# Layer 0 experts in blocks of 256 rows instead of 512

## Chip, cores and metric

The kernel is one program on one core of a Trainium2 chip. The metric is the device time of one launch in microseconds. The kernel before took 2081.01 us (median of 3 runs, 2080.31 to 2081.31).

## What is computed

Two transformer layers over x of 4 x 1024 rows with 256 columns, each a modulated attention-like part and a modulated mixture of experts. The change is in layer 0's experts, and in a table that layer 1's first part reads:

```python
# layer 0: 8 experts, 2 of them per row, hidden width 512
probs = jax.nn.sigmoid(logits); scores, indices = jax.lax.top_k(probs, 2)
g = silu(einsum('th,ehi->tei', xf, gate_w)); u = einsum('th,ehi->tei', xf, up_w)
combined = einsum('tei,eih,te->th', g * u, down_w, w)     # w: the two scores, 0 elsewhere
# layer 1: powers of a complex number per column, over 1024 positions
prog = jnp.power(ph[None, :], jnp.arange(length)[:, None])
```

The kernel computes only the two experts chosen per row: 4096 x 2 = 8192 pairs of row and expert.

## The kernel before

Routing (`dense_and_router`) sends each row twice into a buffer in DRAM, `slots0`, sorted by expert. `block_table` then cuts each expert's rows into blocks of `BLK0` rows, the last one padded with zero rows, and writes for every block its expert and its first slot. As the counts are known only on the chip, the number of blocks is fixed at the most that can be needed: `NB0` = (8192 + 8 x 511) // 512 = 23.

`gated_blocks` runs over these blocks. All five engines have their own program, written out by hand, and meet at semaphores; `sweep` makes a hardware loop of two blocks a pass and leaves the last ones unrolled. A block n has its own set of weights, even where its neighbour is of the same expert: 3072 fp32 numbers a partition (gate, up and down).

Every product is done in three passes on a split of fp32 into a rounded part and a remainder (`PASSES`): high x high, high x low, low x high. So each operand is made twice: ScalarE writes the rounded part, and VectorE or GpSimd subtracts it from the original.

For block n:

- SP loads the rows of block n+1 (`load_rows`), the weights of block n+2 (`load_weights`, into one of two staging buffers), then waits for the results of block n and stores them.
- ScalarE (L1983 on) does for each of four chunks f of the hidden width: silu of the gate result (L1999), the rounded copy of the chunk before, a = silu x up, into aT (L1995), and behind the first and the second chunk the rounded copy of the weights of block n+1 (`round_weights`, L1987: 2048 columns, then 1024). That copy waits until the down products of block n-1, which used the same weight buffer, are done. At the end it copies hT of block n+1 (L1982).
- GpSimd subtracts, in two pieces as well, to get the remainder of the weights of block n+1 (L1924). When both are done, TensorE may begin block n+1.
- VectorE multiplies a = up x silu (L2037), subtracts for the remainder of aT (L2031; for chunk 0 behind the multiplication of chunk 1, and so on), then the remainder of hT of block n+1 (L2020), a step of the rotation table (`table_chunk`: four L1187 and four L1191 instructions that turn `CHUNK` columns of powers into the next `CHUNK`), and last copies the results out of PSUM (L2048).
- TensorE does 4 x 12 gate and up products on 512 columns (L1958), the transposes of block n+1's rows (L1944), and 4 groups of 12 down products (L1969), each group when aT of its chunk is complete. The gate and up products of chunk f wait for the multiplication of chunk f-2.

The results of a block take two PSUM banks (`dd[0]`, `dd[1]`), each with two tiles of 128 rows by 256 columns.

The powers table starts with `first_powers`, short VectorE steps at the end of the routing stage, and has `CHUNKS` = 22 pieces of 48.

Two other places depend on `BLK0`: zero rows behind each expert's last one (two DMAs an expert of `BLK0`/2 rows, L1303) and the zeroed spare slots (`SPARE0` x `BLK0` rows).

Of the kernel before, what the change touches and what calls it, by code (L numbers as in the profile page):

```python
# [12 lines left out]
F32 = mybir.dt.float32  # L13
# [22 lines left out]
ROUND = 1.5 * 2.0 ** 23  # L36
E = 8
FF0, FF1 = 512, 1024
BLK0 = 512
NB0 = (2 * TOK + E * (BLK0 - 1)) // BLK0  # L40
STRIDE0 = TOK + BLK0
SPARE0 = NB0 - 2 * TOK // BLK0
# [5 lines left out]
STATS_STEPS = 19  # L48
RING = 6
SET0_LOADED = (48, 48 + 32)  # L50
CHUNK = 48
CHUNKS = -(-SEQ // CHUNK)
PHASOR_ENDS = (11, 25, 36, 54, 62)
PHASOR_STEPS = PHASOR_ENDS[-1]
POWER_STEPS = 140
CHUNK_STEPS = 4 * KD
ZERO = 512
DROP = 1 << 20
# [1085 lines left out]
def first_powers(dve, env):  # L1144

    rot0, step_c, tmp, scratch, tab = (env[k] for k in ("rot0", "step_c", "tmp", "scratch", "tab"))
    n = counter(PHASOR_STEPS)
    t = [tmp[:, i] for i in range(8)]
    c, s = t[2], t[3]

    def tt(out, in0, in1, op):
        dve.tensor_tensor(out, in0, in1, op).then_inc(tab, 1)
        dve.wait_ge(tab, n())

    dve.memset(rot0[:, 0, :, 0:1], 1.0).then_inc(tab, 1)
    dve.memset(rot0[:, 1, :, 0:1], 0.0).then_inc(tab, 1)
    dve.wait_ge(tab, n(2))
    m = 1
    while m < CHUNK:
        w = min(m, CHUNK - m)  # L1160
        rotate(dve, lambda i, k: rot0[:, i, k, 0:w], lambda i, k: rot0[:, i, k, m:m + w], c, s, scratch, w, tab, n)
        if w < m:
            tt(t[0], c, step_c[:, 0], ALU.mult)
            tt(t[1], s, step_c[:, 1], ALU.mult)
            tt(t[4], c, step_c[:, 1], ALU.mult)
            tt(t[5], s, step_c[:, 0], ALU.mult)
            tt(step_c[:, 0], t[0], t[1], ALU.subtract)
            tt(step_c[:, 1], t[4], t[5], ALU.add)
            break
        if m == CHUNK % 32:  # L1170
            dve.tensor_copy(step_c[:, 0], c).then_inc(tab, 1)
            dve.tensor_copy(step_c[:, 1], s).then_inc(tab, 1)
            dve.wait_ge(tab, n(2))
# [661 lines left out]
def gated_blocks(nc, A, env):  # L1835

    with ExitStack() as st:
# [9 lines left out]
        WIN = 2 * KD * FF  # L1847
        WOUT = FK * D
        N_W = 3
        FREE = 4  # L1850
        staging, w_part = env["staging"], env["w_part"]
        rows = sb("rows", [P, 2, TPG, D])
# [4 lines left out]
        ysb = sb("ysb", [P, 2, TPG, D])  # L1857
# [29 lines left out]
        @block.sync  # L1887
        def _(sp):
            def load_weights(v, buf):

                load_set(sp, A, env, 0, v, buf, w_loaded[buf], lambda: sp.wait_ge(w_ready, v + 1))

            def load_rows(n, s):
                at = sp.value_load(env["first_slot"][0:1, bass.ds(n, 1)], min_val=0,
                                   max_val=E * STRIDE0 + (SPARE0 - 1) * BLK0)
                sp.wait_ge(rows_used, n + 1)
                sp.dma_start(rows[:, s % 2], src[bass.ds(at, BLK), :].rearrange("(t p) d -> p t d", p=P)
                             ).then_inc(rows_loaded[s % 2], 16)
            sp.sem_inc(w_loaded[0], 16 * N_W)
            load_rows(0, 0)  # L1900
            load_weights(1, 1)

            def body(n, i, s):
                if not last(n):
                    load_rows(n + 1, s + 1)
                v = next_set(n, 2)
                if v is not None:
                    load_weights(v, s)
                sp.wait_ge(dd_done, 2 * n + 2 + 2)
                sp.dma_start(dst[bass.ds(n * BLK, BLK), :].rearrange("(t p) d -> p t d", p=P), ysb[:, s]  # L1910
                             ).then_inc(y_stored[s], 16)
# [22 lines left out]
        @block.tensor  # L1934
        def _(pe):
            pe.sem_inc(dd_ready, FREE)
            pe.sem_inc(rows_used, 2)

            def transposes(n, i, s):
                pe.wait_ge(hT_done, n * KD + KD)  # L1940
                pe.wait_ge(rows_loaded[s], 16 * (i + 1))
                for t in range(TPG):
                    for j in range(KD):
                        m = pe.transpose(tp[j][:, t * P:(t + 1) * P], rows[:, s, t, j * P:(j + 1) * P], ident[:, :])  # L1944
                m.then_inc(rows_used, 1)
            transposes(0, 0, 0)

            def body(n, i, s):
                w = w_part[s]
                pe.wait_ge(w_ready, n + 1 + 2)  # L1950
                pe.wait_ge(hT_done, n * KD + 2 * KD)
                for f in range(FK):
                    pe.wait_ge(a_ready, n * FK + f + 1)
                    for m, to in enumerate((gp, upp)):
                        for k in range(KD):
                            c = (m * KD + k) * FF + f * P
                            for q, (pw, ph) in enumerate(PASSES):
                                mm = pe.matmul(to[f % 2][:, :], w[:, pw, c:c + P], hT[:, ph, k, :],  # L1958
                                               start=k == 0 and q == 0, stop=k == KD - 1 and q == 2)
                    mm.then_inc(gu_ready, 1)  # L1960
                if not last(n):
                    transposes(n + 1, i + s, 1 - s)
                for u in range(2):
                    pe.wait_ge(dd_done, 2 * n + u + 1)
                for k in range(FK):
                    pe.wait_ge(a_done, n * FK + k + 1)
                    for t in range(TPG):
                        for q, (pa, pw) in enumerate(PASSES):
                            mm = pe.matmul(dd[t // 2][:, (t % 2) * D:(t % 2 + 1) * D], aT[:, pa, k, t * P:(t + 1) * P],  # L1969
                                           w[:, pw, WIN + k * D:WIN + (k + 1) * D],  # L1970
                                           start=t % 2 == 0 and k == 0 and q == 0, stop=k == FK - 1 and q == 2,
                                           skip_group_check=True)
                        if k == FK - 1 and t % 2 == 1:
                            mm.then_inc(dd_ready, 1)
            sweep(pe, body)

        @block.scalar
        def _(act):
            def copy_hT(n):
                act.wait_ge(rows_used, n + 1 + 2)  # L1980
                for j in range(KD):
                    act.activation(hT[:, 0, j, :], tp[j][:, :], ACT.Copy).then_inc(hT_hi, 1)  # L1982

            def round_weights(q, v, par, loads):
                act.wait_ge(w_loaded[par], 16 * N_W * loads)
                act.wait_ge(dd_ready, 2 * (v - 1) + FREE)
                act.activation(w_part[par][:, 0, PIECES[q]], staging[par][:, PIECES[q]], ACT.Copy).then_inc(w_hi, 1)  # L1987
            act.sem_inc(w_hi, 2)
            round_set0(act, env, 0)
# [2 lines left out]
            def body(n, i, s):  # L1992
# [3 lines left out]
                v = next_set(n, 1)  # L1996
                for f in range(FK):
                    act.wait_ge(gu_ready, n * FK + f + 1)
                    act.activation(silu[:, f % 2], gp[f % 2][:, :], ACT.Silu).then_inc(silu_ready, 1)  # L1999
# [10 lines left out]
        def _(dve):  # L2010
# [16 lines left out]
            def body(n, i, s):  # L2027
# [939 lines left out]
```

## Time and profile before

| what | us |
|---|---|
| median of 3 runs | 2081.01 |
| profiled execution | 2080.4 |
| its span, first to last instruction | 2078.6 |
| expert stage of layer 0, first to last matmul | 744.6 to 1156.4 |
| VectorE busy in the span | 1288.8 |
| TensorE busy in the span | 1596.1 |

The page cuts the span in 40 slices of 52 us; the stage is slices 15 to 22. A digit is the busy share in tenths, and PEclk the granted TensorE clock in tenths of 2.4 GHz:

```
PE   5989798955999279999999414442399999999870
DVE  4767676774675757777777679995234334343465
ACT  2675757561433145454544124332245344453320
POOL 4002020001144634433334577445211100111246
PEclk8979898986988679999999755555699999999985
```

Times in the rows below are microseconds from the span's start. In a timeline a row is one instruction or several alike; "idle before" is how long its engine had had nothing, and what ended that.

### The profile page before, as it was taken

Reading aid. Unit: us, or ns where it says so; the run is one execution under the profiler, and the core shown is the slowest. Engines: PE = TensorE matmul, PEld = TensorE weight load, DVE = VectorE, ACT = ScalarE, POOL = GpSimd, SP = SyncE. Lnnn points to the kernel's source line nnn. Section 1 sums busy time; section 2 is a strip of 40 time slices with the busy share of each in tenths; the row PEclk is TensorE's granted clock in tenths of the full one; section 3 lists DMA queues with packets and bytes.
Section 4 is the critical chain, followed back from the end, with each engine's and each line's share of the span. In section 5 each row is a group of like instructions: output and inputs, shape, how many; then the busy total and the mean of one; then the engine's idle time right before and its main releaser. Section 6 shows DMA issues by size and latency. Waiting matters only on the chain. (4 is left out here: it accounts for less than half of the span.)

```text
span 2078.6 us, 26496 instructions
## 1 busy us (share of the span) xinstructions
PE 1596.1 (77%) x8864; PEld 1258.6 (61%) x8864; DVE 1288.8 (62%) x2648; ACT 871.7 (42%) x1501; POOL 648.1 (31%) x426
## 2 busy tenths in 40 slices
PE   5989798955999279999999414442399999999870
PEld 2434353513888268888888213332398999999870
DVE  4767676774675757777777679995234334343465
ACT  2675757561433145454544124332245344453320
POOL 4002020001144634433334577445211100111246
PEclk8979898986988679999999755555699999999985
DMA  8400000000011544444443411002212232122225
GB/s 300 170 1 2 0 0 0 1 1 31 1 41 41 187 137 151 151 141 143 138 147 118 145 55 51 24 33 73 93 39 88 75 91 74 37 88 75 77 70 164
DMA packets 116797, 169.27 MB, mean 81 GB/s; under 512 B 9960, under 2 KB 84584, under 8 KB 116592
## 3 DMA queue, kind: packets, MB, share of 16 engines
q1 hardware_dynamic: 104432, 134.75, 19.8%
q0 software_dynamic: 12288, 33.57, 5.0%
q8 instruction: 39, 0.64, 0.1%
q14 instruction: 38, 0.31, 0.0%
HBM read 106.10 MB, written 62.18 MB: 81 GB/s over the span
## 5 line engine op out<-in xcount | busy, mean ns | idle before, releaser
L2170 PE MATMUL ex_gp<-ex_hT,w_part 128*128 128x432 f32 x1152 | 249.9, 372 | 27.6 <-DVE ex_aT L2276 25.0
L2170 PEld LDWEIGHTS ex_gp<-ex_hT,w_part 128*128 128x128 f32 x1152 | 222.6, 196 | 43.4 <-DVE ex_aT L2276 30.9
L2199 PE MATMUL ex_yp<-ex_aT,w_part 128*128 128x432 f32 x1152 | 231.4, 359 | 0.0
L2228 ACT ACTIVATE ex_gp<-ex_gp 128x432 f32<-128x432 f32 x192 | 99.7, 519 | 297.2 <-PE ex_gp L2170 297.2
L2199 PEld LDWEIGHTS ex_yp<-ex_aT,w_part 128*128 128x128 f32 x1152 | 214.7, 188 | 8.8
L2276 DVE TENSOR_TENSOR ex_aT<-ex_gp,ex_aT 128x432 fp32r<-128x432 f32 x192 | 114.1, 606 | 135.2 <-ACT ex_aT L2232 135.2
L2136 POOL TENSOR_TENSOR w_part<-staging_all,w_part 128x2048 fp32r<-128x2048 f32 x14 | 63.8, 4574 | 378.1 <-ACT w_part L2224 378.1
L2031 DVE TENSOR_TENSOR ex_aT<-ex_a,ex_aT 128x512 fp32r<-128x512 f32 x92 | 160.1, 1740 | 2.3
L1969 PE MATMUL ex_dd<-ex_w_part,ex_aT 128*128 128x256 f32 x1104 | 143.5, 286 | 1.5
L1958 PE MATMUL ex_gp<-ex_hT,ex_w_part 128*128 128x512 f32 x552 | 142.1, 393 | 2.1 <-DVE ex_hT L2020 2.1
L1958 PE MATMUL ex_up<-ex_hT,ex_w_part 128*128 128x512 f32 x552 | 140.6, 390 | 0.0
L1969 PEld LDWEIGHTS ex_dd<-ex_w_part,ex_aT 128*128 128x128 f32 x1104 | 135.0, 191 | 6.1 <-DVE ex_aT L2031 6.0
L2037 DVE TENSOR_TENSOR ex_a<-ex_up,ex_silu 128x512 f32<-128x512 f32 x92 | 63.6, 692 | 101.4 <-ACT ex_silu L1999 96.8
L2284 DVE COPY ex_yT<-ex_yp 128x432 f32<-128x432 f32 x48 | 29.2, 608 | 154.0 <-PE ex_yp L2199 154.0
L1999 ACT ACTIVATE ex_silu<-ex_gp 128x512 f32<-128x512 f32 x92 | 55.2, 600 | 164.5 <-PE ex_up L1958 164.5
L1924 POOL TENSOR_TENSOR ex_w_part<-ex_staging,ex_w_part 128x2048 fp32r<-128x2048 f32 (+1 forms) x22 | 81.6, 3728 | 127.7 <-ACT ex_w_part L1987 127.7
L1924 POOL TENSOR_TENSOR ex_w_part<-staging_all,ex_w_part 128x2048 fp32r<-128x2048 f32 (+1 forms) x22 | 81.6, 3736 | 114.9 <-ACT ex_w_part L1987 114.9
L1958 PEld LDWEIGHTS ex_up<-ex_hT,ex_w_part 128*128 128x128 f32 x552 | 104.1, 189 | 21.8
L1958 PEld LDWEIGHTS ex_gp<-ex_hT,ex_w_part 128*128 128x128 f32 x552 | 102.9, 190 | 22.9 <-issue 2.5
L526 POOL TENSOR_TENSOR at_oT<-at_sums,at_den 128x512 f32<-128x512 f32 x16 | 20.9, 1308 | 303.5 <-DVE at_den L982 303.5
L2232 ACT ACTIVATE ex_aT<-ex_gp 128x432 fp32r<-128x432 f32 x192 | 99.1, 531 | 0.0
L2302 POOL DMA_INDIRECT ring<-y,get x64 | 65.8, 1028 | 91.8 <-DMA y<-ex_ysb 37.2
(362 smaller groups left out, 3286.6 us busy)
## 6 DMA issues: line engine op xcount, KB each, us to landing
slots<-zero SPq DMA_DIRECT2D x70, 256.0 KB, 4.0
staging_all<-L_ffn_w SPq DMA_DIRECT2D x16, 1024.0 KB, 9.5
ex_rows<-slots SPq DMA_DIRECT2D x23, 512.0 KB, 3.9
y<-ex_ysb SPq DMA_DIRECT2D x23, 512.0 KB, 3.0
ex_rows<-slots SPq DMA_DIRECT2D x24, 432.0 KB
y<-ex_ysb SPq DMA_DIRECT2D x24, 432.0 KB
staging_all<-L_ffn_gate_w SPq DMA_DIRECT2D x12, 512.0 KB, 4.8
staging_all<-L_ffn_up_w SPq DMA_DIRECT2D x12, 512.0 KB, 5.8
```

Source lines behind the costliest of these rows:

```text
L1924: i = pool.tensor_tensor(w_part[par][:, 1, c], staging[par][:, c], w_part[par][:, 0, c].bitcast(F32), ALU.subtract)
L1958: mm = pe.matmul(to[f % 2][:, :], w[:, pw, c:c + P], hT[:, ph, k, :], start=k == 0 and q == 0, stop=k == KD - 1 and q == 2)
L1969: mm = pe.matmul(dd[t // 2][:, (t % 2) * D:(t % 2 + 1) * D], aT[:, pa, k, t * P:(t + 1) * P], w[:, pw, WIN + k * D:WIN + (k + 1) * D], sta ...
L2031: dve.tensor_tensor(aT[:, 1, f, :], a[:, f % 2], aT[:, 0, f, :].bitcast(F32), ALU.subtract).then_inc(a_done, 1)
L2037: dve.tensor_tensor(a[:, f % 2], upp[f % 2][:, :], silu[:, f % 2], ALU.mult).then_inc(a_ready, 1)
L2136: i = pool.tensor_tensor(w_part[par][:, 1, c], staging[:, c], w_part[par][:, 0, c].bitcast(F32), ALU.subtract)
L2170: mm = pe.matmul(gp[f % NA][:, 0:BLK], w_part[s // NB1 % 2][:, pw, c:c + P], hT[:, ph, k, :], start=k == 0 and q == 0, stop=k == KD - 1 an ...
L2199: mm = pe.matmul(yp[j][:, 0:BLK], w[:, pw, c:c + P], aT[:, pa, k, :], start=k == 0 and q == 0, stop=k == FK - 1 and q == 2)
L2228: act.activation(gp[f % NA][:, 0:BLK], gp[f % NA][:, 0:BLK], ACT.Silu).then_inc(a_ready, 1)
L2232: act.activation(aT[:, 0, f, :], gp[f % NA][:, 0:BLK], ACT.Copy).then_inc(a_hi, 1)
L2276: dve.tensor_tensor(aT[:, 1, f, :], gp[f % NA][:, 0:BLK], aT[:, 0, f, :].bitcast(F32), ALU.subtract).then_inc(a_done, 1)
L2302: pool.indirect_dma_start(env["ring"][:, k % RING, :], None, y, bass.IndirectOffsetOnAxis(ap=env["get"][:, c, t:t + 1], axis=0)).then_inc( ...
```

## The change

`BLK0` goes from 512 to 256, so `NB0` becomes (8192 + 8 x 255) // 256 = 39. All tiles of a block are half as long. The four 128-row tiles of results become two, which fit one PSUM bank: `dd[s]` belongs to the blocks of one parity, with one semaphore step a block instead of two (`FREE` 4 to 2). Weights and their split stay as they were per block. `CHUNK` goes from 48 to 32, a power of two, so that `first_powers` needs no special case, and `CHUNKS` becomes 32; VectorE's loop covers the first 30 blocks, the other 9 are unrolled.

```diff
-BLK0 = 512
+BLK0 = 256
-CHUNK = 48
+CHUNK = 32
-POWER_STEPS = 140
+POWER_STEPS = 126
...
-        FREE = 4
+        FREE = 2
+        TILES = BLK // P
...
-                sp.wait_ge(dd_done, 2 * n + 2 + 2)
+                sp.wait_ge(dd_done, n + 1 + 2)
...
-                for t in range(TPG):
+                for t in range(TILES):
...
-                                mm = pe.matmul(to[f % 2][:, :], w[:, pw, c:c + P], hT[:, ph, k, :],
+                                mm = pe.matmul(to[f % 2][:, 0:BLK], w[:, pw, c:c + P], hT[:, ph, k, :],
...
-                for u in range(2):
-                    pe.wait_ge(dd_done, 2 * n + u + 1)
+                pe.wait_ge(dd_done, n + 1)
...
-                            mm = pe.matmul(dd[t // 2][:, (t % 2) * D:(t % 2 + 1) * D], aT[:, pa, k, t * P:(t + 1) * P],
+                            mm = pe.matmul(dd[s][:, t * D:(t + 1) * D], aT[:, pa, k, t * P:(t + 1) * P],
...
-                act.wait_ge(dd_ready, 2 * (v - 1) + FREE)
+                act.wait_ge(dd_ready, v - 1 + FREE)
...
-                for u in range(2):
-                    dve.wait_ge(dd_ready, 2 * n + u + 1 + FREE)
-                    dve.tensor_copy(ysb[:, s, 2 * u:2 * u + 2, :], dd[u][:, :].rearrange("p (t d) -> p t d", d=D)
-                                    ).then_inc(dd_done, 1)
-            sweep(dve, body)
+                dve.wait_ge(dd_ready, n + 1 + FREE)
+                dve.tensor_copy(ysb[:, s], dd[s][:, :].rearrange("p (t d) -> p t d", d=D)).then_inc(dd_done, 1)
+            with dve.Fori(0, (CHUNKS - 1) // 2) as i:
+                for s in range(2):
+                    body(i * 2 + s, i, s)
+            for n in range(CHUNKS - 1 - (CHUNKS - 1) % 2, NBLK):
+                body(n, n // 2, n % 2)
```

## Rows read from the trace of the kernel before

**Rows 1.** Windows view: length; busy us of PE, PEld, DVE, ACT, POOL; clock; DMA share.

```profile
744.60:1156.40 411.80, 410.15 (x2384) 360.32 (x2384) 301.43 (x443) 199.14 (x282) 163.20 (x44) 1.00 0.41 137
```

**Rows 2.** Timeline of one block: start, duration, engine, line, what, idle before.

```profile
907.23 1.55 PE L1958 MATMUL ex_gp<-ex_hT,ex_w_part 128*128 128x512 f32 x6
...
910.17 0.60 ACT L1999 ACTIVATE ex_silu<-ex_gp 128x512 f32<-128x512 f32 x1 [4.98 <-PE ex_up L1958]
...
910.67 1.91 ACT L1987 ACTIVATE ex_w_part<-staging_all 128x2048 fp32r<-128x2048 f32 x1
...
912.65 7.43 POOL L1924 TENSOR_TENSOR ex_w_part<-staging_all,ex_w_part 128x2048 fp32r<-128x2048 f32 x2 [10.45 <-ACT ex_w_part L1987]
...
914.13 3.70 DVE L2031 TENSOR_TENSOR ex_aT<-ex_a,ex_aT 128x512 fp32r<-128x512 f32 x1
...
918.54 2.08 DVE L2031 TENSOR_TENSOR ex_aT<-ex_a,ex_aT 128x512 fp32r<-128x512 f32 x1
...
918.93 6.33 PE L1969 MATMUL ex_dd<-ex_w_part,ex_aT 128*128 128x256 f32 x48
...
921.34 1.47 DVE L2031 TENSOR_TENSOR ex_aT<-ex_a,ex_aT 128x512 fp32r<-128x512 f32 x2
...
923.93 0.70 DVE L1187 TENSOR_SCALAR scratch<-rot_all,step_c 128x48 f32 x4
...
925.09 1.09 PE L1958 MATMUL ex_gp<-ex_hT,ex_w_part 128*128 128x512 f32 x4
```

**Rows 3.** Groups by line and shape in the stage: busy us, mean ns, idle before.

```profile
L1924 POOL TENSOR_TENSOR ex_w_part<-ex_staging,ex_w_part 128x2048 fp32r<-128x2048 f32 x11 | 50.7, 4611 | 127.7 <-ACT ex_w_part L1987 127.7
L1924 POOL TENSOR_TENSOR ex_w_part<-ex_staging,ex_w_part 128x1024 fp32r<-128x1024 f32 x11 | 31.3, 2846 | 0.0
...
L1987 ACT ACTIVATE ex_w_part<-ex_staging 128x2048 fp32r<-128x2048 f32 x11 | 21.0, 1909 | 0.0
...
L1987 ACT ACTIVATE ex_w_part<-ex_staging 128x1024 fp32r<-128x1024 f32 x11 | 11.6, 1050 | 0.0
```

**Rows 4.** Lines of a later stage with 256 columns: duration ns min/median/max.

```profile
L2676 DVE TENSOR_TENSOR md_s<-md_s,modb x32: 405/418/425, 1172.4 to 1347.2; 128x256 f32<-128x256 f32 x32
L2567 ACT ACTIVATE md_s<-md_y,weight x32: 491/502/508, 1169.5 to 1339.5; 128x256 f32<-128x256 f32 x32
```

**Rows 5.** Timeline of TensorE in the dense stage and at the experts' start.

```profile
607.72 2.32 PE L1426 MATMUL dn_dd<-dn_w_part,dn_aT 128*128 128x256 f32 x18
...
614.54 2.39 PE L1426 MATMUL dn_dd<-dn_w_part,dn_aT 128*128 128x256 f32 x12 [2.58 <-DVE dn_aT L1704]
...
661.88 2.02 PE L1426 MATMUL dn_dd<-dn_w_part,dn_aT 128*128 128x256 f32 x12 [2.63 <-DVE dn_aT L1704]
...
744.61 2.92 PE L1958 MATMUL ex_gp<-ex_hT,ex_w_part 128*128 128x512 f32 x6 [2.09 <-DVE ex_hT L2020]
...
747.33 2.02 PE L1958 MATMUL ex_up<-ex_hT,ex_w_part 128*128 128x512 f32 x6
```

**Rows 6.** Windows of the dense stage; third number from the end is the granted clock.

```profile
607.70:614.50 6.80, 4.03 (x32) 3.62 (x30) 6.36 (x13) 3.80 (x9) 5.32 (x5) 1.00 0.21 77
617.00:625.30 8.30, 8.30 (x28) 7.20 (x28) 5.06 (x10) 0.00 (x0) 2.36 (x2) 0.50 0.00 0
```

**Rows 7.** Timeline of SP in the block of rows 2.

```profile
910.41 0.38 SPq L1897 DMA_DIRECT2D ex_rows<-slots  x1
...
912.96 0.42 SPq L1818 DMA_DIRECT2D ex_staging<-L_ffn_down_w  x1
```

**Rows 8.** DMA view of the stage: issues by line, KB, median us to landing.

```profile
ex_rows<-slots SPq DMA_DIRECT2D x21, 512.0 KB, 3.9
...
staging_all<-L_ffn_down_w SPq DMA_DIRECT2D x10, 512.0 KB, 6.7
```

**Rows 9.** Timeline of SP and GpSimd ahead of the stage.

```profile
699.20 15.07 SPq L1303 DMA_DIRECT2D slots<-zero  x16
...
727.69 0.97 POOL L1334 DMA_INDIRECT slots<-dn_hall,put  x1 [0.30 <-issue]
```

More of the change, by code:

```diff
@@ L1159, in first_powers @@
     while m < CHUNK:
[L1160 to L1173, printed above, removed]
+        rotate(dve, lambda i, k: rot0[:, i, k, 0:m], lambda i, k: rot0[:, i, k, m:2 * m], c, s, scratch, m, tab, n)
         tt(t[0], c, c, ALU.mult)
@@ L1179, in first_powers @@
         m *= 2
+    dve.tensor_copy(step_c[:, 0], c).then_inc(tab, 1)
+    dve.tensor_copy(step_c[:, 1], s).then_inc(tab, 1)
+    dve.wait_ge(tab, n(2))
     assert n(0) == POWER_STEPS, n(0)
@@ L1849, in gated_blocks @@
         N_W = 3
-        FREE = 4
+        FREE = 2
+        TILES = BLK // P
         staging, w_part = env["staging"], env["w_part"]
-        rows = sb("rows", [P, 2, TPG, D])
+        rows = sb("rows", [P, 2, TILES, D])
         hT = sb("hT", [P, 2, KD, BLK], F32R)
@@ L1856, in gated_blocks @@
         aT = sb("aT", [P, 2, FK, BLK], F32R)
-        ysb = sb("ysb", [P, 2, TPG, D])
+        ysb = sb("ysb", [P, 2, TILES, D])
         tp = [bank(f"tp{i}") for i in range(KD)]
@@ L1962, in body @@
                     transposes(n + 1, i + s, 1 - s)
-                for u in range(2):
-                    pe.wait_ge(dd_done, 2 * n + u + 1)
+                pe.wait_ge(dd_done, n + 1)
                 for k in range(FK):
                     pe.wait_ge(a_done, n * FK + k + 1)
-                    for t in range(TPG):
+                    for t in range(TILES):
                         for q, (pa, pw) in enumerate(PASSES):
-                            mm = pe.matmul(dd[t // 2][:, (t % 2) * D:(t % 2 + 1) * D], aT[:, pa, k, t * P:(t + 1) * P],
+                            mm = pe.matmul(dd[s][:, t * D:(t + 1) * D], aT[:, pa, k, t * P:(t + 1) * P],
                                            w[:, pw, WIN + k * D:WIN + (k + 1) * D],
-                                           start=t % 2 == 0 and k == 0 and q == 0, stop=k == FK - 1 and q == 2,
+                                           start=t == 0 and k == 0 and q == 0, stop=k == FK - 1 and q == 2,
                                            skip_group_check=True)
-                        if k == FK - 1 and t % 2 == 1:
-                            mm.then_inc(dd_ready, 1)
+                mm.then_inc(dd_ready, 1)
             sweep(pe, body)
@@ L1981, in copy_hT @@
                 for j in range(KD):
-                    act.activation(hT[:, 0, j, :], tp[j][:, :], ACT.Copy).then_inc(hT_hi, 1)
+                    act.activation(hT[:, 0, j, :], tp[j][:, 0:BLK], ACT.Copy).then_inc(hT_hi, 1)
             def round_weights(q, v, par, loads):
                 act.wait_ge(w_loaded[par], 16 * N_W * loads)
-                act.wait_ge(dd_ready, 2 * (v - 1) + FREE)
+                act.wait_ge(dd_ready, v - 1 + FREE)
                 act.activation(w_part[par][:, 0, PIECES[q]], staging[par][:, PIECES[q]], ACT.Copy).then_inc(w_hi, 1)
@@ L1998, in body @@
                     act.wait_ge(gu_ready, n * FK + f + 1)
-                    act.activation(silu[:, f % 2], gp[f % 2][:, :], ACT.Silu).then_inc(silu_ready, 1)
+                    act.activation(silu[:, f % 2], gp[f % 2][:, 0:BLK], ACT.Silu).then_inc(silu_ready, 1)
                     if f > 0:
@@ L2019, in rest_of_hT @@
                     dve.wait_ge(hT_hi, n * KD + j + 1)
-                    dve.tensor_tensor(hT[:, 1, j, :], tp[j][:, :], hT[:, 0, j, :].bitcast(F32), ALU.subtract
+                    dve.tensor_tensor(hT[:, 1, j, :], tp[j][:, 0:BLK], hT[:, 0, j, :].bitcast(F32), ALU.subtract
                                       ).then_inc(hT_done, 1)
@@ L2036, in body @@
                         dve.wait_ge(a_done, n * FK + f - 1)
-                    dve.tensor_tensor(a[:, f % 2], upp[f % 2][:, :], silu[:, f % 2], ALU.mult).then_inc(a_ready, 1)
+                    dve.tensor_tensor(a[:, f % 2], upp[f % 2][:, 0:BLK], silu[:, f % 2], ALU.mult).then_inc(a_ready, 1)
                     if f > 0:
```

## The prediction

> **What bounds the kernel now.** I read the page's slices first, then the windows of the expert stage, then its timeline, and last what each waiting instruction waits for. The stage runs from 744.6 to 1156.4 us: 411.8 us for 23 blocks, 17.9 us a block. In it TensorE is busy 410.15 us at the full granted clock; VectorE has 301 us, ScalarE 199 us and GpSimd 163 us, the DMA engines 0.41 of their time [rows 1]. So PE sets the time today, and all else fits beneath it. The question is what fits beneath a shorter block.
>
> The timeline of one block [rows 2] shows a second chain that today just fits. With t counted from the block's first matmul (907.23): the first gate/up group ends, silu starts at 2.94; behind it in ScalarE's order stands the rounding of the *next* block's weights (3.44, 1.91 us long); when that ends, GpSimd begins its two subtractions (5.42, together 7.43 us, to 12.85). While they run, VectorE's subtraction for aT, which reads two SBUF tensors as GpSimd's does, does not run: queued at 6.90 it ends at 10.60 (3.70 us; two undisturbed ones, at 921.34, take 1.47); the next one is held to 13.39, 0.54 after GpSimd's end. The last pair ends at 15.58, and PE, which began its down products at 11.70, reaches the next block at 17.86. PE waits almost nowhere, but the chain ends only 2.3 us ahead of it, and 7.4 us of it is GpSimd work on weights, whose size has nothing to do with the block's rows.
>
> **PE's own work.** A block goes from 48 matmuls of 512 columns, 48 of 256 and 8 transposes to 48 + 24 of 256 columns and 4 transposes. 18 back-to-back 256-column matmuls took 2.32 us, the last some 0.28 us long in itself: (2.32 - 0.28)/17 = 0.12 us each [rows 5]. The 4 transposes, of 128 columns, take no more than that each. So 72 x 0.12 + 0.5 = 9.1 us a block, 39 x 9.1 = 354 us against 411.8: 58 us less PE work, if PE stays the bound.
>
> **Weights.** Rounding, splitting and loading are per block: 38 times instead of 22, at unchanged size. GpSimd pays 4.61 + 2.85 us, ScalarE 1.91 + 1.05 us [rows 3]. GpSimd's 7.4 us can't start earlier than in the block before, because the buffer is that of the block two before, and the rounding waits for that one's down products and stands behind silu. So the chain is rewritten with halved operands and whole weights.
>
> Prices: VectorE on 128x256 takes 0.42 us [rows 4]. ScalarE's two pieces of 2048 and 1024 differ by 0.86 us, 0.84 ns an element [rows 3]; 256 elements less bring silu and the copies from 0.60 to 0.39 (the 256-wide ScalarE row, another form, has 0.50 [rows 4]; with it the block is 0.1 to 0.2 us longer).
>
> The new block, full clock, t from its first matmul: group 0 ends 1.44, silu 1.64 to 2.03, rounding of piece one 1.93 to 3.84 (it starts before silu has drained, as today), GpSimd piece one 3.9 to 8.5. Silu 1, the copy of a 0 and rounding of piece two follow on ScalarE to about 5.3. VectorE's aT subtraction 0 is queued at 4.5 and held; it ends 0.3 after GpSimd, 8.8. GpSimd's second piece runs on to 11.1 (2.31 and 0.28 of waiting for VectorE). VectorE multiplies a 2 (to 9.25), then subtraction 1 is held to 11.1 and ends at 11.4; a 3 at 11.85, subtractions 2 and 3 at 12.2 and 12.75. PE: its 48 gate/up products and 4 transposes are done by 6.5; then it waits. Down group k=0 8.9 to 9.6, wait, k=1 from 11.45, k=2, k=3 to 13.7. The remainder of hT for the next block is ready at 13.5, its weights at 11.2. The block takes **13.7 us**, with PE idle about 2.3 us ahead of k=0 and 1.8 us ahead of k=1. (The same steps with today's durations give 15.5 for the last subtraction; the trace has 15.58.)
>
> The Trainium skill, page "SBUF — State Buffer", section "SBUF: two separate sides", calls the port pair of VectorE and GpSimd an exclusive lock held for the whole instruction, not a shared bandwidth. The held subtractions [rows 2] agree; were it shared, rival C below would hold.
>
> **The clock.** This new idling has its price. In the dense stage PE waited 2.58 us ahead of 614.54, and again 2.63 us ahead of 661.88 [rows 5]; the granted clock was 1.00 before the first wait and 0.50 (1.2 GHz) from 617.0 to 625.3 behind it [rows 6]. A busy PE gets 2.4 GHz back: this stage begins at 1.2 GHz and has a mean of 1.00 [rows 1, 5]. Here two waits that sum to 4 us stand close together in every block. At 1.2 GHz a 512-column matmul took (747.33 - 744.61)/6 = 0.453 us [rows 5]; half, 0.227 us, is my estimate for 256 columns. What of PE is on the path: down groups 1 to 3 (18 x 0.107 = 1.9 us more) and group 0 of the next block (12 x 0.107 = 1.3 us more); all other PE work lies beneath GpSimd's. So a block lies between 13.7 (clock held) and 16.9 us. I take 15.9: the down groups come right after the waits and are counted whole, of group 0 a quarter, since PE is then busy and the clock comes back.
>
> The Trainium skill, "TensorE: Matmul & The Clock Gate", section "HAM oscillation — how this bites in real kernels", describes kernels that wait in every round of their loop and lose the full clock in every round. By that rule taken whole each block would pay both terms, 16.9 us, which is rival E; with the clock held it would be 13.7, rival B.
>
> **What is hidden.** Loads: 2.0 MB a block instead of 2.5. Today SP issues the rows at t = 3.2 and the last part of the weights at 5.7 [rows 7], behind VectorE's result copy, which comes no later in the new block. That part lands 6.7 us after issue [rows 8], at t = 12.4, and is needed at t = 2 of the next block, 15.7 at the earliest. The rows take 3.9 us [rows 8] and land at about 7.1, while PE waits anyway; 1.5 us later and k=0 would be late. VectorE's result copy (one instead of two) and the table steps (31 of 32 columns instead of 21 of 48, eight instructions each, four of which took 0.70 at 48 columns [rows 2]) stand behind the hT remainder, in time in which VectorE would wait for PE or for the next silu: free, and 1.4 us a block at most if that cover went. Entry to the stage: the 16 zero fills, now of half the size, are issued by 714.3; GpSimd's row of sends, untouched, goes on to the one at 727.69 [rows 9] and ends it. VectorE's fewer short steps and the block table, now 39 columns wide, lie beneath those sends. Half the rows of block 0 bring the first matmul perhaps 1.5 us forward (an estimate: half the transposes and half of hT in front of it). Code after the stage reads the same y rows.
>
> **Sum.** 38 blocks x 15.9 + 10 for the last (nothing to split) = 614, less 411.8, less 1.5 = +201 us. The profiled execution took 2080.4 us (span 2078.6 and 1.8 around it), 0.6 below the median. Forecast: 2281 us.
>
> **Rivals.**
> A, the forecast: 2281, own range 2260 to 2300. 64%.
> B, the clock holds through waits of 2 us: 38 x 13.7 + 10 - 413.3 = +117, 2198. For it: neither single wait is as long as 2.58 us. Against it: there are two of them with under 1 us of work between. 13%; 4% more for times between A and B.
> C, GpSimd and VectorE only slow each other: the subtractions are early, and the block ends when its successor's weights are there, 11.2 us: 38 x 11.2 + 10 - 413.3 = +22, 2103. Against: subtractions of 3.70 and 2.08 us. 4%.
> D, the other side: PE remains the bound, 354 + 2 - 413.3 = -57, 2023. It decides where GpSimd's work ends within PE's 9.1 us, that is where it takes under 5.2 us from t = 3.9; its rows have 7.4. That would also be so if the split ran a block further ahead, which the rounding's wait forbids. 3%.
> E, the clock does not come back in the next block: both PE terms whole, 16.9, 2319; with 1.2 GHz throughout, PE alone needs 72 x 0.227 + 1 = 17.3 us, 2338. 12%.
>
> **Range and chances.** 2190 to 2320 takes in A, B and the upper bound of a block (16.9, 2319), and leaves C, D and the rest of E outside. No change (within 0.2%, 4 us, about what a measurement can tell) has 1%, faster 3%, slower 96%.
>
> **What would show it.** In the profile after: GpSimd's pairs still 7.4 us, each starting some 4 us into a block; period 15 to 17 us; VectorE's aT subtractions with two long ones per block (about 4.3 and 2.1 us); new PE idle ahead of the down products, released by VectorE; the granted clock of the stage near 0.8 instead of 1.00. I would be wrong if PE were still over 95% busy at full clock, if the subtractions took 0.42 us throughout, or if rows or weights ended PE's waits.

## The result, and the profile after

The kernel with 39 blocks takes **2262.9 us** (median of 4 runs, 2260.1 to 2264.5) against 2080.7 beside it: 1.088 times the time, interval 1.087 to 1.090, 182 us longer. The forecast was 2281, +201. The profiled execution took 2260.05 us, 179.65 more than that of before, and this is where they lie: the expert stage of layer 0 lasts from 738.30 to 1332.52 us, 594.2 us instead of 411.8 (+182.4); it is entered 6.3 us earlier; and what follows it takes 925.8 us instead of 922.3, code that is the same in both.

The page's slices of after (tenths busy, tenths of the granted clock; the stage is slices 14 to 24):

```profile
PE   5898989659991777777777752444249999999970
...
DVE  4776766756765677777776668999524333333455
...
POOL 4020200010435344444444447754511111110246
PEclk8999998869895788888888875555569999999985
```

Where PE stood at 9 in the stage it stands at 7, and the clock at 8 instead of 9 or more. No engine is busy all the time any more; that is the look of a chain of waits. The windows view of after says the same in numbers (the columns of [rows 1]: length, busy time of PE, PEld, DVE, ACT, POOL, granted clock, DMA share):

```profile
738.30:1332.50 594.20, 453.04 (x2960) 429.32 (x2960) 419.87 (x675) 254.75 (x481) 268.66 (x76) 0.83 0.40 132
908.50:917.30 8.80, 6.56 (x53) 6.12 (x53) 5.74 (x5) 4.67 (x8) 4.96 (x2) 1.00 0.62 206
918.20:924.90 6.70, 5.24 (x25) 5.15 (x25) 5.26 (x15) 2.24 (x4) 1.21 (x1) 0.50 0.01 4
```

and of the block ahead, whose last 18 matmuls run from 904.87 to the next block at 908.44:

```profile
904.50:907.80 3.30, 2.93 (x13) 2.94 (x14) 3.05 (x13) 0.96 (x3) 0.02 (x1) 0.50 0.00 0
907.90:908.40 0.50, 0.50 (x6) 0.50 (x6) 0.24 (x2) 0.00 (x0) 0.00 (x0) 1.00 0.00 0
```

PE is idle for 594.2 - 453.0 = 141 us of the stage, where it was idle for 1.7. It is busy 43 us longer than before although its work became smaller, since part of it runs at 1.2 GHz. The clock falls to 0.50 at the down products of every block but the last; in every other block it stays there into the next block (to 925.0), in the others it is back half a microsecond ahead of the next block's first product (907.9). The waits of after in the stage, longest sums of PE (engine, line, waited for: us in total, times, longest):

```profile
PE ex_dd L1959 <- DVE ex_aT L2020: 136.4, 76, 2.2
PEld ex_dd L1959 <- issue: 88.9, 38, 2.4
PEld ex_dd L1959 <- DVE ex_aT L2020: 63.5, 38, 1.7
```

Of PE's 141 idle us 136.4 lie in 76 waits, two in each of 38 blocks, ahead of the down products (line 1959) and ended by VectorE's subtraction for aT (line 2020). The page's groups show that line, and GpSimd's two buffers:

```profile
L2020 DVE TENSOR_TENSOR ex_aT<-ex_a,ex_aT 128x256 fp32r<-128x256 f32 x156 | 273.6, 1754 | 5.9 <-ACT ex_aT L1984 3.2
...
L1915 POOL TENSOR_TENSOR ex_w_part<-ex_staging,ex_w_part 128x2048 fp32r<-128x2048 f32 (+1 forms) x38 | 134.3, 3554 | 177.4 <-ACT ex_w_part L1976 177.4
...
L1915 POOL TENSOR_TENSOR ex_w_part<-staging_all,ex_w_part 128x2048 fp32r<-128x2048 f32 (+1 forms) x38 | 134.4, 3557 | 148.7 <-ACT ex_w_part L1976 148.7
```

VectorE does half the elements per instruction and still needs 1.75 us for a mean one: 156 of them sum to 273.6 us. An undisturbed one takes 0.42. How that comes about is seen in the timeline of one block of after (its answer to [rows 2]; t counts from 908.44):

```profile
908.44 0.88 PE L1949 MATMUL ex_gp<-ex_hT,ex_w_part 128*128 128x256 f32 x6
...
910.08 0.39 ACT L1988 ACTIVATE ex_silu<-ex_gp 128x256 f32<-128x256 f32 x1 [3.74 <-PE ex_up L1949]
910.36 1.90 ACT L1976 ACTIVATE ex_w_part<-staging_all 128x2048 fp32r<-128x2048 f32 x1
...
912.34 7.07 POOL L1915 TENSOR_TENSOR ex_w_part<-staging_all,ex_w_part 128x2048 fp32r<-128x2048 f32 x2 [7.82 <-ACT ex_w_part L1976]
...
912.91 4.27 DVE L2020 TENSOR_TENSOR ex_aT<-ex_a,ex_aT 128x256 fp32r<-128x256 f32 x1
...
917.28 0.42 DVE L2026 TENSOR_TENSOR ex_a<-ex_up,ex_silu 128x256 f32<-128x256 f32 x1
...
917.33 0.96 PE L1959 MATMUL ex_dd<-ex_w_part,ex_aT 128*128 128x256 f32 x6 [2.14 <-DVE ex_aT L2020]
917.63 2.07 DVE L2020 TENSOR_TENSOR ex_aT<-ex_a,ex_aT 128x256 fp32r<-128x256 f32 x1
...
919.75 4.21 PE L1959 MATMUL ex_dd<-ex_w_part,ex_aT 128*128 128x256 f32 x18 [1.46 <-DVE ex_aT L2020]
...
920.71 0.42 DVE L2020 TENSOR_TENSOR ex_aT<-ex_a,ex_aT 128x256 fp32r<-128x256 f32 x1 [0.15 <-ACT ex_aT L1984]
...
923.75 1.42 PE L1949 MATMUL ex_gp<-ex_hT,ex_w_part 128*128 128x256 f32 x6
```

The silu ends 2 us into the block, the rounding of the next block's weights stands behind it, GpSimd starts at t = 3.90, and VectorE's first subtraction is held until GpSimd changes from its first instruction to its second, its second one until GpSimd is done (919.41). PE waits 2.14 and 1.46 us. The last 18 matmuls, at half clock, take 4.00 us to the next block. Blocks alternate between 15.31 and some 15.4 us; the mean over 38 is 15.39. In the longer ones, whose group 0 starts at half clock, everything behind it comes 0.5 us later and the last 18 matmuls take 3.57 us to the next block.

### The profile page after: what moved, and what is told of

Its sections match the earlier page's. It is cut to its first block and busy times, and to the rows that moved or that the text cites. A ratio compares the mean times of both kernels' runs of the same rounds, so it can differ in the third digit from the quotient of the medians.

```text
span 2258.3 us, 29022 instructions
## 1 busy us (share of the span) xinstructions
PE 1639.5 (73%) x9436; PEld 1331.2 (59%) x9436; DVE 1406.2 (62%) x2867; ACT 927.0 (41%) x1701; POOL 751.3 (33%) x458
## 5 line engine op out<-in xcount | busy, mean ns | idle before, releaser
L1959 PE MATMUL ex_dd<-ex_w_part,ex_aT 128*128 128x256 f32 x936 | 190.6, 377 | 136.4 <-DVE ex_aT L2020 136.4
L2020 DVE TENSOR_TENSOR ex_aT<-ex_a,ex_aT 128x256 fp32r<-128x256 f32 x156 | 273.6, 1754 | 5.9 <-ACT ex_aT L1984 3.2
L1959 PEld LDWEIGHTS ex_dd<-ex_w_part,ex_aT 128*128 128x128 f32 x936 | 174.0, 280 | 152.4 <-issue 88.9
L1915 POOL TENSOR_TENSOR ex_w_part<-ex_staging,ex_w_part 128x2048 fp32r<-128x2048 f32 (+1 forms) x38 | 134.3, 3554 | 177.4 <-ACT ex_w_part L1976 177.4
L1915 POOL TENSOR_TENSOR ex_w_part<-staging_all,ex_w_part 128x2048 fp32r<-128x2048 f32 (+1 forms) x38 | 134.4, 3557 | 148.7 <-ACT ex_w_part L1976 148.7
L1949 PE MATMUL ex_gp<-ex_hT,ex_w_part 128*128 128x256 f32 x936 | 153.0, 304 | 7.2 <-DVE ex_hT L2009 2.4
L2026 DVE TENSOR_TENSOR ex_a<-ex_up,ex_silu 128x256 f32<-128x256 f32 x156 | 66.2, 424 | 130.1 <-ACT ex_silu L1988 121.8
L1949 PE MATMUL ex_up<-ex_hT,ex_w_part 128*128 128x256 f32 x936 | 138.7, 285 | 0.0
L1984 ACT ACTIVATE ex_aT<-ex_a 128x256 fp32r<-128x256 f32 x156 | 65.3, 419 | 176.9 <-DVE ex_a L2026 176.9
L1988 ACT ACTIVATE ex_silu<-ex_gp 128x256 f32<-128x256 f32 x156 | 59.4, 381 | 161.0 <-PE ex_up L1949 161.0
```

The costliest lines, as they stand in the source:

```text
L1915: i = pool.tensor_tensor(w_part[par][:, 1, c], staging[par][:, c], w_part[par][:, 0, c].bitcast(F32), ALU.subtract)
L1949: mm = pe.matmul(to[f % 2][:, 0:BLK], w[:, pw, c:c + P], hT[:, ph, k, :], start=k == 0 and q == 0, stop=k == KD - 1 and q == 2)
L1959: mm = pe.matmul(dd[s][:, t * D:(t + 1) * D], aT[:, pa, k, t * P:(t + 1) * P], w[:, pw, WIN + k * D:WIN + (k + 1) * D], start=t == 0 and k ...
L1984: act.activation(aT[:, 0, f, :], a[:, f % 2], ACT.Copy).then_inc(a_hi, 1)
L2020: dve.tensor_tensor(aT[:, 1, f, :], a[:, f % 2], aT[:, 0, f, :].bitcast(F32), ALU.subtract).then_inc(a_done, 1)
L2026: dve.tensor_tensor(a[:, f % 2], upp[f % 2][:, 0:BLK], silu[:, f % 2], ALU.mult).then_inc(a_ready, 1)
```

## Experiments

Stage and period are read from each trace: from the first gate/up product to the end of the last down product, and the mean distance of two blocks' first products. The clock is the granted one of the stage. "Before" is the kernel before beside the same runs. e1 to e4 were run once each, as was "before" beside them; where "before" was run 16 times (beside e5, e6, r2, r3) its times lie between 2075.7 and 2083.3.

| kernel | us | before | stage, us | period, us | clock |
|---|---|---|---|---|---|
| after | 2262.9 | 2080.7 | 594.2 | 15.39 | 0.83 |
| e1: thin subtractions | 2041.7 | 2076.4 | 380.0 | 9.76 | 0.99 |
| e2: six pieces | 2175.2 | 2076.4 | 514.3 | 13.26 | 0.90 |
| e3: rounding first | 2155.1 | 2076.4 | 485.5 | 12.54 | 0.96 |
| e4: spare matmuls | 2192.2 | 2076.4 | 534.7 | 13.84 | 0.99 |
| e5: table of 48 | 2261.9 | 2079.6 | 594.3 | 15.39 | 0.83 |
| e6: before, thin | 2072.3 | 2079.6 | 404.5 | 17.62 | 1.00 |
| r2: GpSimd early | 2070.3 | 2079.6 | 403.4 | 10.38 | 0.99 |
| r3: VectorE takes a third | 2053.8 | 2079.6 | 392.3 | 10.09 | 0.99 |
| e7: before, r3's edits | 2074.4 | 2077.3 | 404.6 | 17.63 | 1.00 |

The theory: GpSimd's two long instructions hold VectorE's subtractions (13.8 us a block, with PE waiting twice), and the clock that those waits cost adds the rest. The rivals left after the result: the time could be in GpSimd's amount of work rather than in the holding; in the order on ScalarE alone; in the clock alone; or in the other half of the change, the rotation table.

**e1, GpSimd's subtractions cut to their first 64 columns.**

```diff
                 for q, c in enumerate(PIECES):
+                    c = slice(c.start, c.start + 64)
                     pool.wait_ge(w_hi, 2 * v + q + 1)
...
```

(The lines left out fill the second weight buffer's remainder once, ahead of the loop. In each set of weights the remainder of the other 2944 columns is left out.)

> The changed kernel, with GpSimd's two subtractions per block cut from 2048 and 1024 columns to 64 each (the remainder of the weights is left out, all else is as in the changed kernel). Theory: GpSimd's 7.1 us per block, and the VectorE subtractions that it holds up, set the block's 15.4 us. Then the block falls to PE's own work, 9.1 to 10.1 us (beyond 9.3 the weight loads may end last), the two PE waits go and the stage's clock is back at 1.00: 2263 - 38 x 5.3..6.3 = 2024 to 2062 us. Rival 'more blocks cost more by themselves' (loads, semaphores, SP's issues, fixed costs per instruction): the block stays near 15 us, 2250 to 2263.

2041.7 us: 221 less than after, and 35 less than before. A timeline of e1, one block:

```profile
871.42 0.32 POOL L1917 TENSOR_TENSOR ex_w_part<-staging_all,ex_w_part 128x64 fp32r<-128x64 f32 x1 [8.19 <-ACT ex_w_part L1982]
...
871.99 0.41 DVE L2026 TENSOR_TENSOR ex_aT<-ex_a,ex_aT 128x256 fp32r<-128x256 f32 x1
...
872.12 0.98 PE L1955 MATMUL ex_gp<-ex_hT,ex_w_part 128*128 128x256 f32 x6 [0.64 <-DVE ex_a L2032]
...
874.01 3.12 PE L1965 MATMUL ex_dd<-ex_w_part,ex_aT 128*128 128x256 f32 x24
```

With GpSimd out of the way every subtraction takes 0.42 us, and the 24 down products run as one row with no wait and at full clock. The whole loss, the clock's part with it, hangs on GpSimd. This run is also what rival D would have looked like: PE's own work as the bound. The windows view of its stage:

```profile
738.50:1118.45 379.95, 367.54 (x2960) 357.82 (x2960) 217.65 (x675) 252.72 (x481) 30.57 (x77) 0.99 0.63 207
```

A block takes 9.76 us rather than 9.1, since PE is busy 367.5 us, 9.4 a block, and the other 12.4 us are waits, most of them in the gate/up part like the 0.64 us shown here.

**e2, the same GpSimd work in six instructions.**

```diff
-                    i = pool.tensor_tensor(w_part[par][:, 1, c], staging[par][:, c],
-                                           w_part[par][:, 0, c].bitcast(F32), ALU.subtract)
+                    for at in range(c.start, c.stop, 512):
+                        p = slice(at, at + 512)
+                        i = pool.tensor_tensor(w_part[par][:, 1, p], staging[par][:, p],
+                                               w_part[par][:, 0, p].bitcast(F32), ALU.subtract)
```

> The changed kernel, with GpSimd's two subtractions cut into six of 512 columns: the same work, in smaller instructions. Theory (a VectorE instruction on two SBUF tensors waits until the GpSimd instruction that runs has ended): no subtraction for aT is held for more than about 1.5 us, they are done by t = 9, and the block is then set by the weights, ready at 3.9 + 7.1 + 4 x 0.3 = 12.2 us; with some loss to the clock 12.3 to 13.6: 2263 - 38 x 1.8..3.1 = 2145 to 2195 us. Rival 'only the amount of GpSimd work counts, not the size of its instructions' (ports shared, or the weights late anyway): 2255 to 2270.

2175.2 us, 88 less than after. A timeline of e2, one block:

```profile
879.64 8.23 POOL L1917 TENSOR_TENSOR ex_w_part<-ex_staging,ex_w_part 128x512 fp32r<-128x512 f32 x6 [5.50 <-ACT ex_w_part L1978]
...
880.21 1.00 DVE L2022 TENSOR_TENSOR ex_aT<-ex_a,ex_aT 128x256 fp32r<-128x256 f32 x1
...
881.74 0.91 DVE L2022 TENSOR_TENSOR ex_aT<-ex_a,ex_aT 128x256 fp32r<-128x256 f32 x1
...
883.09 2.42 DVE L2022 TENSOR_TENSOR ex_aT<-ex_a,ex_aT 128x256 fp32r<-128x256 f32 x2
...
885.43 0.74 DVE L2011 TENSOR_TENSOR ex_hT<-ex_tp,ex_hT 128x256 fp32r<-128x256 f32 x2
...
886.10 2.10 DVE L1177 TENSOR_SCALAR scratch<-rot_all,step_c 128x32 f32 x4
...
888.10 1.22 PE L1951 MATMUL ex_gp<-ex_hT,ex_w_part 128*128 128x256 f32 x4 [1.55 <-POOL ex_w_part L1917]
```

GpSimd is busy *longer* here, 8.23 us instead of 7.07, and the kernel is 4% faster: the price is not the amount of GpSimd's work but that a VectorE instruction waits out the whole GpSimd instruction that it meets. The subtractions fall from 4.27 and 2.07 us to about 1, and the clock of the stage is 0.90 instead of 0.83. What is late next is the weights: GpSimd ends at 887.87 and the next block's first product waits 1.55 us for it.

The Trainium skill, "SBUF — State Buffer", section "SBUF: two separate sides", says that whichever of the two starts first gets the shared port pair for its whole instruction. This run agrees: only the length of an instruction was changed, and the held subtractions shrank with it.

**e3, the weights' rounding ahead of silu 0.**

```diff
+                if v is not None:
+                    round_weights(0, v, 1 - s, i + s + 1)
...
-                    if f < 2 and v is not None:
-                        round_weights(f, v, 1 - s, i + s + 1)
+                    if f == 1 and v is not None:
+                        round_weights(1, v, 1 - s, i + s + 1)
```

> The changed kernel, with ScalarE's rounding of the first 2048 weight columns moved ahead of the first silu of the block. Theory (the path runs silu 0, rounding, GpSimd, held subtractions, down products): GpSimd starts at t = 2.1 instead of 3.9 and everything behind it comes 1.8 us earlier: 2263 - 38 x 1.8 = 2195 us, 2185 to 2210. If ScalarE's rounding is not on the path: 2263, or up to 12 us more, since silu 0 then comes 0.3 us later.

2155.1 us, 108 less than after and 30 below the expected range. A timeline of e3, one block (first product at 871.09):

```profile
870.61 1.28 ACT L1976 ACT_TABLE_LOAD   x1 [0.44 <-DMA ex_staging<-L_ffn_down_w]
...
871.90 1.92 ACT L1976 ACTIVATE ex_w_part<-ex_staging 128x2048 fp32r<-128x2048 f32 x1
...
873.83 1.28 ACT L1990 ACT_TABLE_LOAD   x1
873.89 7.08 POOL L1915 TENSOR_TENSOR ex_w_part<-ex_staging,ex_w_part 128x2048 fp32r<-128x2048 f32 x2 [5.54 <-ACT ex_w_part L1976]
...
875.13 0.66 ACT L1990 ACTIVATE ex_silu<-ex_gp 128x256 f32<-128x256 f32 x2
...
876.02 0.98 PE L1949 MATMUL ex_gp<-ex_hT,ex_w_part 128*128 128x256 f32 x6 [1.89 <-DVE ex_a L2028]
...
881.32 2.56 PE L1959 MATMUL ex_dd<-ex_w_part,ex_aT 128*128 128x256 f32 x18 [1.01 <-DVE ex_aT L2022]
```

GpSimd starts at t = 2.80, only 1.1 us earlier than in after: ScalarE loads a table ahead of the rounding and another ahead of silu 0 (1.28 us each), and the weights' landing holds the first. These two loads come once in a pass of two blocks. In the block ahead (first product at 859.04) the same rounding and silu run without one; so the new order alone doesn't call for them in every block, and there GpSimd starts at t = 2.19:

```profile
861.23 7.12 POOL L1915 TENSOR_TENSOR ex_w_part<-staging_all,ex_w_part 128x2048 fp32r<-128x2048 f32 x2 [4.91 <-ACT ex_w_part L1976]
...
868.69 2.56 PE L1959 MATMUL ex_dd<-ex_w_part,ex_aT 128*128 128x256 f32 x18 [1.47 <-DVE ex_aT L2022]
```

The last 18 matmuls begin at t = 10.23 and 9.65 in these two blocks; over the blocks of the stage it is 9.86 in the mean, 1.55 earlier than the 11.41 of e4 below, which has the order of after at full clock. So the schedule gave less than the 1.8 expected, and yet the gain was larger, since those 18 take 2.39 us to the next block (883.71) instead of 4.00. The clock came back with them (0.96 in the stage): in the block shown first PE's waits are 1.89 us among the gate/up products and 1.01 us ahead of k=1, shorter together and further apart than in after. Of the 15.39 - 12.54 = 2.85 us of the mean period, 1.55 are the clock's whole part in after, which e4 measures, and the other 1.30 are the earlier start, less what a clock of 0.96 still costs.

The Trainium skill, "ScalarE: Activation LUTs", section "What ACT_TABLE_LOAD costs", gives some 1.28 us for such a load and another 1.38 of draining; the first agrees, the second doesn't show here: the load at 873.83 begins 0.01 us after the rounding ends, and two silus follow it at 875.13, 0.02 us after its end.

**e4, spare matmuls in PE's waits** (17 ahead of k=0 and 12 ahead of k=1, into the other bank, whose result the next block overwrites; the wait for that bank's copy moves with them).

```diff
-                pe.wait_ge(dd_done, n + 1)
+                pe.wait_ge(dd_done, n + 2)
+
+                def spare(count):
+                    for _ in range(count):
+                        pe.matmul(dd[1 - s][:, 0:BLK], w[:, 0, 0:P], w[:, 0, 0:BLK], start=True, stop=True)
...
+                    if k < 2 and not last(n):
+                        spare((17, 12)[k])
```

> The changed kernel, with 17 spare matmuls of 256 columns on PE ahead of down group 0 and 12 ahead of group 1 (2.0 and 1.4 us of work in waits of 2.15 and 1.47 us); their results are overwritten. It takes PE's idle time away and leaves every wait and dependency. Theory that two of the block's 15.4 us are the granted clock: the clock of the stage is 0.95 or more, the block 13.5 to 13.8, 2263 - 38 x 1.6..1.9 = 2191 to 2202 us, although PE has 38 x 29 matmuls more. Rival 'the clock follows the waits but the time is GpSimd's and VectorE's alone': 2255 to 2275.

2192.2 us, 71 less than after, by adding 29 matmuls to each of 38 blocks. A timeline of e4, one block (first product at 877.85):

```profile
881.75 7.13 POOL L1915 TENSOR_TENSOR ex_w_part<-ex_staging,ex_w_part 128x2048 fp32r<-128x2048 f32 x2 [6.63 <-ACT ex_w_part L1982]
...
882.32 4.30 DVE L2026 TENSOR_TENSOR ex_aT<-ex_a,ex_aT 128x256 fp32r<-128x256 f32 x1
...
884.89 2.28 PE L1958 MATMUL ex_dd<-ex_w_part 128*128 128x256 f32 x17
...
887.08 2.10 DVE L2026 TENSOR_TENSOR ex_aT<-ex_a,ex_aT 128x256 fp32r<-128x256 f32 x1
...
889.23 2.55 PE L1965 MATMUL ex_dd<-ex_w_part,ex_aT 128*128 128x256 f32 x18
```

GpSimd starts at the same t = 3.90 as in after, the holds are the same 4.3 and 2.1 us, the last 18 matmuls start at t = 11.38 (after: 11.31). All that differs is the clock, 0.99, and with it those 18, 2.38 us to the next block (891.61) instead of 4.00, and group 0 in every other block. So the two terms of the sum are measured apart: **13.84 us with the holds at full clock, 15.39 - 13.84 = 1.55 us by the clock**, 59 us over 38 blocks. The clock alone isn't the loss: with it given back the kernel is still 116 us slower than before.

**e5, the table's chunk back to 48.**

```diff
-CHUNK = 32
+CHUNK = 48
```

(and the special case in `first_powers` with it)

> The changed kernel with one part undone: the rotation table in steps of 48 columns again (first_powers with its special case, 22 pieces). Theory (the table steps stand in VectorE's idle time behind the remainder of hT): no difference, 2258 to 2268 us. Rival 'the 10 more table steps are on the path': 14 us less, about 2249.

2261.9 us, ratio 1.088 (1.085 to 1.090) to before, as after. The stage has the same length to 0.1 us. The table's part of the change costs and brings nothing that these runs can tell.

**e6, e1's cut in the kernel before.** The same line in the 512-row kernel:

> The kernel before (blocks of 512), with GpSimd's subtractions cut to 64 columns each as in the first experiment (the remainder of the weights is left out). Theory: the same chain lies beneath PE there, so it is worth only the 0.28 us a block that PE waits ahead of a down group: 2070 to 2081 us. Rival 'the chain costs the kernel before as well': 2040 or less.

2072.3 us, ratio 0.9965 (0.9953 to 0.9977): 7 us, where the same cut brought 221 in after. That is the prediction's "second chain that today just fits": at 17.9 us a block the holds cost 0.33 us of the period, at 9.4 us of PE work (e1) they set the period.

**r2 and r3, a remedy.** In r2 the weights are rounded in pieces of 1024, one behind each of silu 0 to 2, and subtracted by GpSimd in pieces of 512; the gate/up and the down columns have semaphores of their own, so that a block starts without its down weights; rows and weights are loaded ahead of the store. These edits were not tried apart. In r3 VectorE makes the remainder of the 1024 down columns, behind its hT remainder:

```diff
+        down_ready = sem("down_ready")
...
-        PIECES = (slice(0, WIN), slice(WIN, WIN + WOUT))
+        PIECES = tuple(slice(at, at + 1024) for at in range(0, WIN + WOUT, 1024))
...
-                for q, c in enumerate(PIECES):
+                for q, c in enumerate(PIECES[:2]):
+                    pool.wait_ge(w_hi, 3 * (v - 1) + 2 + q + 1)
+                    for at in range(c.start, c.stop, 512):
...
+                pe.wait_ge(down_ready, n + 1 + 2)
...
+                    down = PIECES[2]
+                    dve.wait_ge(w_hi, 3 * n + 2 + 3)
+                    dve.tensor_tensor(w_part[1 - s][:, 1, down], staging[1 - s][:, down],
+                                      w_part[1 - s][:, 0, down].bitcast(F32), ALU.subtract).then_inc(down_ready, 1)
```

> Blocks of 256 with the chain taken off the path: weights rounded and subtracted in smaller pieces (1024 and 512 columns), TensorE waits for the gate and up part ahead of its first product and for the down part only ahead of the down products, and SP issues the loads of rows and weights ahead of the store that would hold them back. Theory: GpSimd starts at t = 3.0, no subtraction for aT is held over 1.5 us, gate and up weights are ready near t = 9, PE's 9.1 us are the bound again: block 9.5 to 10.8, stage 371 to 420, 2081 - 412 - 6 + 371..420 = 2034 to 2083 us; at or below the kernel before. If instead the sum of GpSimd's 7.1 us and VectorE's share of the port sets the pace: 11 to 12 us a block, 2090 to 2130.

> As the kernel above, but VectorE makes the remainder of the 1024 down columns (some 1.2 us) behind that of hT, so that GpSimd has 4.6 us a block. Theory: block 9.4 to 10.5 us, 2030 to 2072 us, a little below the kernel above if GpSimd ends last there, a little above it if VectorE does.

r2: 2070.3 us, ratio 0.9962 (0.9947 to 0.9977). r3: **2053.8 us, ratio 0.9877 (0.9857 to 0.9897)**, 1.2% below the kernel before and 9% below after. A timeline of r3, one block (first product at 863.47, the next at 873.82):

```profile
866.53 5.42 POOL L1921 TENSOR_TENSOR ex_w_part<-ex_staging,ex_w_part 128x512 fp32r<-128x512 f32 x4 [4.21 <-ACT ex_w_part L1985]
...
869.32 1.48 DVE L2029 TENSOR_TENSOR ex_aT<-ex_a,ex_aT 128x256 fp32r<-128x256 f32 x1
...
872.28 1.70 PE L1968 MATMUL ex_dd<-ex_w_part,ex_aT 128*128 128x256 f32 x12 [0.46 <-DVE ex_aT L2029]
...
873.15 1.21 DVE L2043 TENSOR_TENSOR ex_w_part<-ex_staging,ex_w_part 128x1024 fp32r<-128x1024 f32 x1
873.82 0.40 PE L1957 MATMUL ex_gp<-ex_hT,ex_w_part 128*128 128x256 f32 x2
```

VectorE does the third piece in 1.21 us, and GpSimd ends at 871.95, 1.87 us ahead of the next block. Some hold remains in this block (1.48 us), and one wait of about half a microsecond (0.46) ahead of the last 12 down products; the period is 10.09 where e1, with hardly any GpSimd work, has 9.76.

**e7, r3's edits in the kernel before.**

> The edits of r3_dve_down (smaller pieces, down weights by VectorE, loads ahead of the store, separate waits) put into the kernel before, with its blocks of 512 and its table of 48. Theory (PE is the bound there, so the chain has only 0.3 us a block to give): as with the thin split, 2069 to 2082 us, so that the gain of r3_dve_down over it, some 20 us, is that of the blocks of 256. Rival 'the edits alone make the gain': 2050 to 2060.

2074.4 us, ratio 0.9983 (0.9971 to 0.9995). So r3's gain isn't in its edits alone: in 512-row blocks they bring 3 us by the medians (7 by the stage, 404.6 for 411.8), in 256-row blocks 209 us over after. Only with the chain off the path does the smaller blocks' PE work count, 367.5 us in e1 for 410.2 before, 43 less. Of these r3 gets 12 in the stage (392.3 for e7's 404.6); by the medians of the two it is 21, and the rest lies outside the stage, where times differ by as much between kernels with the same code there (917 to 926 us behind it).

## Why the prediction was right, and where its sizes were off

The direction, the mechanism and the range were right; the size missed by 19 us (+201 against +182), and most of that is one term. The range of 2190 to 2320 took in rival B as well, so that landing in it decides nothing on the clock; A's own range, 2260 to 2300, was met 3 us above its lower end.

- **What bounds the kernel before.** Right: e6 takes the chain away and gains 7 us there, so PE was the bound and the chain fitted beneath it.
- **PE's own work.** Too small: 354 us forecast, 9.1 a block; 367.5 in e1, 9.4 a block, so that the change takes 43 us off PE and not 58. It isn't on the path of after and cost the forecast nothing. It also puts D's time too low.
- **The hand schedule.** Right to 0.2 us a block. At the block of [rows 2]'s answer above: silu at t = 1.64 (forecast 1.64), GpSimd at 3.90 (3.9), subtraction 0 ends at 8.74 (8.8), subtraction 1 at 11.26 (11.4), the last at 12.69 (12.75). At full clock it gives 13.7; e4 measured 13.84. It held because it took the order on ScalarE and the hold over the whole instruction from the trace and halved only what scales with the rows.
- **The clock term.** Mis-sized: 2.2 us a block forecast, 1.55 measured, and 0.65 x 38 = 25 us too much. The down groups 1 to 3 were counted whole at 1.2 GHz, against PE's bare pace, +1.9: measured, they take 4.00 us to the next block where they run at half clock throughout and 3.57 in the block ahead (904.87 to 908.44), where the clock is back at 1.00 for the last 0.5 us; a mean of 3.79 against 2.38 in e4 is +1.4. Group 0 of the next block, counted at a quarter (0.3), costs 0.5 in every other block (six products in 1.42 us at 923.75) and nothing in the others (0.88 at 908.44). The short schedule, 13.7 for 13.84, gave 5 us of this back, by chance.
- **The rivals.** B (the clock holds) fell: 0.50 between the second wait and the next block; e4 shows what B would have been, 2192 us, against 2198 forecast. E fell: the clock is back at 1.00 within group 0 of every other block (925.0) and ahead of it in the rest (907.9). (Its 2338, for 1.2 GHz throughout, is some 2336 by its own terms.) The Trainium skill, "TensorE: Matmul & The Clock Gate", section "HAM oscillation — how this bites in real kernels", describes a kernel that loses the full clock in every round of its loop; this trace agrees, as each of the 38 blocks with waits loses it, but only for a part of the block's work: 16.9 us a block was too dear. C fell by the 4.27 us of one subtraction, and e2 shows why. D fell; e1 shows what it would have been, 2042 us, 19 above its forecast of 2023.
- **The hidden parts.** Table steps, result copy, rows and weights: right, e5 and the waits of after show none of them. The table's cover is thinner in other orders: in e2 its four steps took 2.10 us instead of 0.67, behind GpSimd.
- **The entry.** GpSimd's last send and the first product, in a timeline of after:

```profile
723.13 0.97 POOL L1324 DMA_INDIRECT slots<-dn_hall,put  x1 [0.30 <-issue]
...
738.30 1.43 PE L1949 MATMUL ex_gp<-ex_hT,ex_w_part 128*128 128x256 f32 x5 [2.36 <-DVE ex_hT L2009]
```

  From the send to the product 15.2 us, where [rows 9] and [rows 5] have 744.61 - 727.69 = 16.9: 1.75 us gained, 1.5 forecast. The other 4.6 us lie ahead of the send. GpSimd's sends are the same there, but not all that runs beside them: the zero fills are half the size and VectorE has fewer short steps. The executions of this study enter the stage at 738.3 to 742.8 us with 256 rows and at 740.6 to 744.8 with 512, and e3 and e4, with the same code up to there, at 742.8 and 738.5, so such differences come without the change; what causes them was not tried. The 3.5 us behind the stage are of the same kind (917 to 926 us over all the traces).
- **The last block.** 9.4 us, forecast 10.

The expectation of e3 missed in the same term: the clock was treated as an amount per block that stays when the waits change. The table loads of the new order on ScalarE were not seen either; they work the other way.

## What to carry to other kernels

When a block is made smaller, ask which work in it does not shrink, here 7.1 us of weight splitting, and rewrite the block's schedule with that work at full length: if it sits in another engine's way, it becomes the period. GpSimd's long instructions beside VectorE's two-operand work were better cut short (e2: 88 us for four lines), and better still given in part to VectorE with the loads and waits rearranged (r3). And an idle PE can cost twice, here by 3.6 us of waits and 1.55 us of clock a block, so a schedule that is right at full clock is only the lower bound.

## What the runs showed of the hardware that was not expected

- Two PE waits of 2.14 and 1.46 us with 0.96 us of products between them brought the granted clock to 0.50 in every block; in e3, with waits of 1.89 and 1.01 us and 4.3 us between them in the block shown, its mean over the stage was 0.96. e2, with one wait of some 1.55 us ahead of each block and none longer among the products, has a mean of 0.90.
- 29 matmuls more in each block made the kernel 71 us faster (e4).
- VectorE's subtraction of two SBUF operands is not the only form that GpSimd holds: four tensor-scalar steps of 32 columns took 2.10 us beside GpSimd's pieces (e2), 0.67 otherwise. The hT remainder, which reads PSUM, took 0.74 beside the same pieces and 0.75 in after, where GpSimd had ended.
- Cutting GpSimd's two instructions into six lengthened them from 7.07 to 8.23 us in all, 1.16 us more; how much of it is waiting for VectorE was not measured.
